# The memory stage's weights, identity and causal mask prepared inside the mixer's program

**Trace summary.** The page is one execution under the profiler, slowest core; times in us unless marked ns, Lnnn a source line. Parts: engine busy times, 40 slices in busy tenths (PEclk is TensorE's granted clock), DMA queues, the critical chain, the costliest instruction groups (busy, mean ns, idle before and its releaser), DMA issues. The chain is left out here.

```text
span 4678.4 us, 62466 instructions
## 1 busy us (share of the span) xinstructions
PE 4458.7 (95%) x20999; PEld 2205.9 (47%) x20999; DVE 4245.2 (91%) x12247; ACT 4115.0 (88%) x2831; POOL 290.6 (6%) x313
## 2 busy tenths in 40 slices
PE   8499999999999999999999999999999999978798
PEld 7344444444444444444444444444444444447454
DVE  7699999999999999999999999999999999857577
ACT  4299999999999999999999999999999999976111
POOL 0000000000000000000000000000000000000011
PEclk8599999999999999999999999999999999988899
DMA  8366666677766676667766766666766766620564
GB/s 217 85 160 161 156 164 166 158 167 167 171 160 155 159 172 157 154 159 185 165 155 160 172 160 156 156 163 168 167 162 157 176 155 159 153 55 1 202 235 174
DMA packets 230069, 739.69 MB, mean 158 GB/s; under 512 B 25537, under 2 KB 59666, under 8 KB 220402
## 3 DMA queue, kind: packets, MB, share of 16 engines
q1 hardware_dynamic: 205170, 649.17, 52.7%
q0 software_dynamic: 24320, 86.00, 11.2%
q10 hardware_dynamic: 256, 0.52, 0.1%
HBM read 698.89 MB, written 70.26 MB: 164 GB/s over the span
## 5 line engine op out<-in xcount | busy, mean ns | idle before, releaser
L939 PE MATMUL acc<-weight,table 128*128 128x512 f32 x7680 | 3389.2, 595 | 23.5 <-ACT weight L1024 23.4
L1068 DVE TENSOR_TENSOR weight<-tile_a,tile_b 128x2048 f32<-128x2048 f32 x960 | 2212.1, 2305 | 122.2 <-DMA tile_b<-sT_all 54.1
L939 PEld LDWEIGHTS acc<-weight,table 128*128 128x128 f32 x7680 | 1433.2, 190 | 1726.5 <-issue 1643.0
L1017 ACT ACTIVATE weight<-weight 128x2048 f32<-128x2048 f32 x960 | 1824.0, 1900 | 54.7 <-DVE weight L1068 52.4
L1024 ACT ACTIVATE weight<-weight 128x2048 f32<-128x2048 f32 x960 | 1820.8, 1897 | 0.0
L939 PE MATMUL acc<-moved,table 128*128 128x512 f32 x512 | 230.2, 592 | 0.0
L1870 DVE SCALAR_TENSOR_TENSOR gated<-ps_h,nb,gateB 128x1024 f32<-128x1024 f32 x128 | 158.5, 1279 | 76.4 <-PE ps_h L1722 66.1
L1081 DVE MATCH_REPLACE8 rest<-listed,sims 128x64 f32<-128x64 f32 x1024 | 207.9, 217 | 0.0
L1085 DVE MATCH_REPLACE8 rest<-listed,rest 128x64 f32<-128x64 f32 x1024 | 203.0, 212 | 0.0
L810 POOL DMA_DIRECT2D moved<-sT_all x128 | 107.6, 983 | 1045.1 <-DMA moved<-sT_all 1043.5
L1079 DVE MAX8 listed<-sims 128x8 f32<-128x64 f32 x1024 | 159.1, 219 | 9.2 <-PE sims L851 6.8
(11 more groups left out here) (229 smaller groups left out, 3419.1 us busy)
## 6 DMA issues: line engine op xcount, KB each, us to landing
tile_a<-sT_all SPq DMA_DIRECT2D x512, 512.0 KB, 8.0
tile_b<-sT_all SPq DMA_DIRECT2D x256, 512.0 KB, 8.2
moved<-sT_all SPq DMA_DIRECT2D x128, 512.0 KB, 7.5
moved<-sT_all POOLq DMA_DIRECT2D x128, 512.0 KB
gateB<-gates_dram SPq DMA_DIRECT2D x64, 1024.0 KB, 5.9
sT_all<-sT SPq DMA_DIRECT2D x64, 512.0 KB, 5.7
rdenB<-rows_all SPq DMA_DIRECT2D x64, 512.0 KB, 12.9
table_sorted<-in_table SPq DMA_DIRECT2D x16, 1024.0 KB, 11.9
```

What stands on the lines that cost most here:

```text
L939: last = mm(acc[u % 2][:, cc], table[:, jp, i, low, :], buffer(u, d)[:, low, cc], start=c == 0, stop=c == CHUNKS - 1)
L1017: a.activation(buffer(u, d)[:], buffer(u, d)[:], ACT.Prelu, alpha=STEEP).then_inc(q["bent"], 1)
L1068: v_.tensor_tensor(weight[n % RING][:], spread(tile_a[i % A_RING][:], 1, 2), tile_b[:, 2 * jp:2 * jp + 2], ALU.add).then_inc(q["sum_dve"], 1)
```

**Starting point.**

- time, median of 3 runs: 4693.88 us (4688.69 to 4700.74)
- the profiled execution: its own time, its span: 4680.19 us, 4678.4 us
- mean granted TensorE clock: 0.973
- busy, share of the span: PE 95%, DVE 91%, ACT 88%, PEld 47%, POOL 6%
- DMA: 739.69 MB, mean 158 GB/s

**Reference program.**

```python
# memory stage (x: 128 images, 64 tokens, 64 features)
q = (x @ Wq_pk).reshape(b, n, P, HEADS, DIM_KEY).transpose(2, 0, 1, 3, 4)
sim = jnp.einsum('pbnhd,pkhd->pbnhk', q, pk_keys)      # score_w = Wq_pk folded with pk_keys
scores, idx = jax.lax.top_k(sim, PK_TOPK)
...
q = (x @ Wq).reshape(b, n, HEADS, DIM) * DIM ** (-0.5)  # wq_all
k = jnp.einsum('bnhk,bnhkd->bnhd', kv_scores, keys_table[ind])
v = jnp.einsum('bnhk,bnhkd->bnhd', kv_scores, values_table[ind])
sim = jnp.einsum('bihd,bjhd->bhij', q, k)
causal = jnp.tril(jnp.ones((n, n), dtype=bool))         # causal
sim = jnp.where(causal, sim, neg)
attn = jax.nn.softmax(sim, axis=-1)
...
# the whole
h = _L0_tok_ref(x, L0_tok_W, L0_tok_b)
h = _layernorm(h + _L0_attn_ref(h, ...))                # the mixer
h = _layernorm(h + _L0_ffn_ref(h, ...))                 # the memory stage
h = _layernorm(h + _L1_attn_ref(h, ...))                # the recurrence
h = _layernorm(h + _L1_ffn_ref(h, ...))                 # the experts
```

**Modification.** The block between the mixer and the memory stage is gone. Its loads are issued at the head of the mixer's second program, ahead of the loads of token block 2; the mask is made there on GpSimd; TensorE multiplies projection and keys after `first(1)`, into the mixer's own PSUM tile `ps_T`, which is widened from 64 to 128 partitions for it; VectorE makes the splits and copies after `convolve(0)` and ahead of `scan(0)`. The first transposes into `ps_T` wait until its contents are read. The four results live in a scope around mixer and memory stage.

```diff
@@ -169,6 +169,12 @@
             self.row[name] = self.rowb[:, at:at + n]
             at += n
 
+    def memory_weights(self, front):
+        self.score_w = self.sb("score_w", [P, 2, HEADS, 2 * NK], F32R, front)
+        self.wq_all = self.sb("wq_all", [P, 2, HEADS * D], F32R, front)
+        self.causal = self.sb("causal", [P, SEQ], F32R, front)
+        self.ident_r = self.sb("ident_r", [P, P], F32R, front)
+
     def sb(self, name, shape, dt=F32, stack=None):
         return (stack or self.stack).enter_context(self.nc.sbuf_tensor(name, shape, dt))
 
@@ -182,8 +188,10 @@
 def program(nc, inputs, out):
     with ExitStack() as stack:
         core = Core(nc, stack, inputs)
-        mixer(core)
-        memory(core)
+        with ExitStack() as front:
+            core.memory_weights(front)
+            mixer(core)
+            memory(core)
         recurrent(core)
         experts(core, out)
     return nc
@@ -230,9 +238,14 @@
         local = [sb(f"local{i}", [E, BLK]) for i in range(2)]
         state = [sb(f"state{i}", [E, BLK]) for i in range(2)]
         norm = Norm(sb, "norm1")
+        wqp = sb("wqp", [KD, 2 * HEADS, 2, D])
+        keys = sb("keys", [KD, 2 * HEADS, NK])
+        wq_in = sb("wq_in", [P, HEADS * D])
+        causal2 = sb("causal2", [P, 2, SEQ])
+        score_w, wq_all, causal, ident_r = core.score_w, core.wq_all, core.causal, core.ident_r
         ps_small = core.ps("ps_small", [P, 512], scope)
         ps_first = core.ps("ps_first", [P, HALF], scope)
-        ps_T = core.ps("ps_T", [D, BLK], scope)
+        ps_T = core.ps("ps_T", [P, BLK], scope)
         ps_wide = core.ps("ps_wide", [E, BLK], scope)
         ps_out = core.ps("ps_out", [P, 2, HALF], scope)
 
@@ -261,6 +274,10 @@
         h1T_ps = core.sem("h1T_ps")
         h1_high = core.sem("h1_high")
         h1_stored = core.sem("h1_stored")
+        keys_in = core.sem("keys_in")
+        masks_made = core.sem("masks_made")
+        score_w_ps = core.sem("score_w_ps")
+        mem_prep = core.sem("mem_prep")
 
         def load_x(sp, b):
             sp.dma_start(X[b % 2][:].rearrange("p t j f -> p t (j f)"),
@@ -355,6 +372,10 @@
                     sp.dma_start(core.table_sorted.rearrange("p h j i l d -> p (h j i) l d")[a:P:A_ROWS, :, low, :],
                                  rows).then_inc(core.table_moved, 16)
 
+                for i in range(2):
+                    sp.dma_start(wqp[:, :, i, :], ins["wqpkT"]).then_inc(keys_in, 16)
+                    sp.dma_start(wq_in[i * D:(i + 1) * D, :], ins["wq"]).then_inc(keys_in, 16)
+                sp.dma_start(keys[:], ins["keysT"]).then_inc(keys_in, 16)
                 for b in range(NBLK):
                     if b + 2 < NBLK:
                         sp.wait_ge(first_ps, b + 1)
@@ -362,8 +383,25 @@
                     for n in range(2):
                         sort_table(2 * b + n)
 
+            @block.gpsimd
+            def _(pool):
+                pool.memset(causal2[:], 0.0).then_inc(masks_made, 1)
+                pool.wait_ge(masks_made, 1)
+                pool.affine_select(out=causal2[:], in_=causal2[:], compare_op=ALU.is_ge, fill=-BIG, base=0,
+                                   pattern=[[-SEQ, 2], [-1, SEQ]], channel_multiplier=1
+                                   ).then_inc(masks_made, 1)
+
             @block.tensor
             def _(pe):
+                def score_weights():
+                    pe.wait_ge(keys_in, 16 * 5)
+                    for h in range(HEADS):
+                        for p in range(2):
+                            last = nc.tensor.matmul(ps_T[:, (h * 2 + p) * NK:(h * 2 + p + 1) * NK],
+                                                    wqp[:, p * HEADS + h].rearrange("k a d -> k (a d)"),
+                                                    keys[:, p * HEADS + h, :], start=True, stop=True)
+                    last.then_inc(score_w_ps, 1)
+
                 def first(b):
                     pe.wait_ge(x_in[b % 2], 16 * (b // 2 + 1))
                     if b > 0:
@@ -407,14 +445,17 @@
                     pe.wait_ge(h1_ready, b + 1)
                     if b > 0:
                         pe.wait_ge(h1_stored, b)
+                    else:
+                        pe.wait_ge(mem_prep, 2)
                     hold(pe, core.passed)
                     for t in range(TILES):
-                        last = nc.tensor.transpose(ps_T[:, t * P:(t + 1) * P], H[:, b * TILES + t, :], ident[:])
+                        last = nc.tensor.transpose(ps_T[0:D, t * P:(t + 1) * P], H[:, b * TILES + t, :], ident[:])
                     last.then_inc(h1T_ps, 1)
 
                 first(0)
                 expand(0)
                 first(1)
+                score_weights()
                 for b in range(NBLK + 2):
                     if 0 <= b - 1 < NBLK:
                         project(b - 1)
@@ -463,7 +504,7 @@
 
                 def high(b):
                     act.wait_ge(h1T_ps, b + 1)
-                    nc.scalar.copy(hT[0:D, b * BLK:(b + 1) * BLK], ps_T[:]).then_inc(h1_high, 1)
+                    nc.scalar.copy(hT[0:D, b * BLK:(b + 1) * BLK], ps_T[0:D, :]).then_inc(h1_high, 1)
 
                 features(0)
                 gate(0)
@@ -532,11 +573,25 @@
 
                 def low(b):
                     dve.wait_ge(h1_high, b + 1)
-                    store_low(nc, hT, b, ps_T).then_inc(h1_stored, 1)
+                    store_low(nc, hT, b, ps_T[0:D, :]).then_inc(h1_stored, 1)
+
+                def memory_weights():
+                    m = Steps(dve, mem_prep)
+                    dve.wait_ge(score_w_ps, 1)
+                    split(nc, m, score_w[:].rearrange("p a h k -> p a (h k)"), ps_T[:])
+                    split(nc, m, wq_all, wq_in[:])
+                    m.did(nc.vector.tensor_copy(ident_r[:], ident[:]))
+                    dve.wait_ge(masks_made, 2)
+                    for i in range(2):
+                        hp = slice(i * SEQ, (i + 1) * SEQ)
+                        m.did(nc.vector.tensor_copy(causal[hp, :], causal2[hp, i, :]))
+                    m.settle()
 
                 for b in range(NBLK + 2):
                     if b < NBLK:
                         convolve(b)
+                    if b == 0:
+                        memory_weights()
                     if 0 <= b - 1 < NBLK:
                         center(b - 1)
                     if 0 <= b - 2 < NBLK:
@@ -558,16 +613,13 @@
             return core.sb(name, shape, dt, scope)
 
 
-        score_w = sb("score_w", [P, 2, HEADS, 2 * NK], F32R)
-        wq_all = sb("wq_all", [P, 2, HEADS * D], F32R)
-        causal = sb("causal", [P, SEQ], F32R)
-        ident_r = sb("ident_r", [P, P], F32R)
+        score_w, wq_all, causal, ident_r = core.score_w, core.wq_all, core.causal, core.ident_r
 
         acc = [core.ps(f"acc{i}", [P, BLK], scope) for i in range(2)]
         side = core.ps("side", [P, BLK], scope)
         sims = core.ps("sims", [P, TILES, 2 * NK], scope)
 
-        names = """keys_in masks_cleared masks_made score_w_ps mem_prep wo_in ones_made
+        names = """wo_in ones_made
             raw_ps sT_ready sT_out sims_ps sims_free mem_step exp_in exp_done thr_ready rden_ready
             rows_ps rows_ready rows_out thr_added rden_in q_ps q_ready
             sum_dve moved_in moved_sum bent w_ready w_used acc_scaled
@@ -577,59 +629,6 @@
         a_in = [core.sem(f"a_in{i}") for i in range(A_RING)]
         b_in = [core.sem(f"b_in{j}") for j in range(B_TILES)]
         table_in = [core.sem(f"table_in{i}") for i in range(QUARTERS)]
-
-
-        with ExitStack() as early_scope:
-            def early(name, shape, dt=F32):
-                return core.sb(name, shape, dt, early_scope)
-
-            wqp = early("wqp", [KD, 2 * HEADS, 2, D])
-            keys = early("keys", [KD, 2 * HEADS, NK])
-            wq_in = early("wq_in", [P, HEADS * D])
-            causal2 = early("causal2", [P, 2, SEQ])
-
-            with nc.Block() as block:
-                @block.sync
-                def _(sp):
-                    for i in range(2):
-                        sp.dma_start(wqp[:, :, i, :], ins["wqpkT"]).then_inc(q["keys_in"], 16)
-                        sp.dma_start(wq_in[i * D:(i + 1) * D, :], ins["wq"]).then_inc(q["keys_in"], 16)
-                    sp.dma_start(keys[:], ins["keysT"]).then_inc(q["keys_in"], 16)
-
-                @block.gpsimd
-                def _(pool):
-                    pool.memset(causal2[:], 0.0).then_inc(q["masks_cleared"], 1)
-                    pool.wait_ge(q["masks_cleared"], 1)
-
-                    pool.affine_select(out=causal2[:], in_=causal2[:], compare_op=ALU.is_ge, fill=-BIG, base=0,
-                                       pattern=[[-SEQ, 2], [-1, SEQ]], channel_multiplier=1
-                                       ).then_inc(q["masks_made"], 1)
-
-                @block.tensor
-                def _(pe):
-                    pe.wait_ge(q["keys_in"], 16 * 5)
-                    for h in range(HEADS):
```

(23 more changed lines are left out.)

**Forecast.** The prediction took the stretch between mixer and memory stage as bound by a serial chain of loads, short matmuls and VectorE work: 17.3 us removed, 3.5 added, 13.8 less on 4693.88 gives 4680, called 4681 for load delay, between 4671 and 4692.

**Outcome.** New time over old: 0.9964, so close to no change.

| | before | after |
|---|---|---|
| time, median of 10 runs | 4693.66 us (4686.73 to 4703.25) | 4680.97 us (4664.82 to 4690.11) |
| ratio to before | | 0.9964 (95% interval 0.9954 to 0.9974) |
| the profiled execution: its own time, its span | 4680.19 us, 4678.4 us | 4690.11 us, 4688.3 us |
| mean granted TensorE clock | 0.973 | 0.972 |
| DMA | 739.69 MB, mean 158 GB/s | 739.69 MB, mean 158 GB/s |

The time falls by 0.36%, between 0.26 and 0.46. The ratio comes from all the runs of both kernels and not from the two medians, whose quotient is 0.9973; so 17 us (12 to 22) are gained by the ratio and 12.7 by the medians. By the two traces alone the kernel would have become slower by 9.9 us. That is no contradiction: the trace before caught an execution 13 us under its median, and the trace after the slowest of the ten.

The account below looks back on a forecast made before the run.

Parts of the forecast that it names:

- What is removed: Between mixer and memory stage: 17.3 us, from the first load's issue at 154.26 us to the first matmul at 171.54, disappear.
- The matmuls are cheaper in the mixer: In the mixer's first block the short matmuls take 3.5 us at clock 1.00, instead of 7.08 us at 0.50.
- The scan of block 0: In the mixer's first block VectorE's scan starts near 33.0 us, 2.7 us later; at the low clock 5.9 us later.
- The mixer's price in all: Over the whole mixer the inserted work adds 3.5 us, in full, with little slack behind it to give them back.
- What follows moves forward with the first matmul: The memory stage's start-up is a chain, so all that follows should move forward with its first matmul.
- The strongest way to slower: In the mixer, late loads hold TensorE or its clock falls earlier and longer: some 24 us more, 4700 us; slower: 0.05.
- delay from the loads: In the mixer's first stretch, transfer engines already at share 1.10 may delay the loads, so 4681 us instead of 4680.
- How near the border: For the whole kernel, 0.27% less, just inside the 0.3% band; chances 0.42 faster, 0.53 within, 0.05 slower.

**Why the prediction was right, and which of its terms was not.**

The main cause of the measured outcome, 4693.66 to 4680.97 us by the medians and 17 us (12 to 22) less by the ratio of all runs, is that the serial program between mixer and memory stage left the path. Before, 17.55 us passed between the mixer's last VectorE instruction and the memory stage's first matmul; after, 0.32 us. Three runs carry this. With only the tiles placed as in the change, and the program kept, the kernel took 4691.77 us beside 4692.14, no difference. With only the loads and the mask moved, the first matmul came 5.6 us earlier and the time fell by 8 us (4 to 12). The changed kernel, compared a second time, gave 4678.62 beside 4693.18 us. Between traces whose mixers began alike (their first 64 matmuls took nearly the same time) the memory stage's first matmul moved by 14.2 us (171.54 to 157.30) and by 19.8 (175.47, with the tiles placed as in the change, to 155.66).

Point by point:

- **What is removed.** The prediction took 17.3 us, from the first load's issue to the memory stage's first matmul, as bare time. The two ends give 17.55 less 0.32, that is 17.2. It splits into 5.6 us until the loads are there, 7.1 of matmuls at a granted clock of 0.50, 4.0 of VectorE and 0.5 to the next program. The last of the loads was there 2.9 us after the start of its issue and 2.3 after its end (157.51). The Trainium skill, "DMA: Bandwidth & Descriptors", section "Anatomy of one DMA — SWDGE (gpsimd) path", has about 2.0 us fixed plus the bytes over 436 GB/s, from which 2.3 us is an estimate for the last load's 128 KB; the trace has it only if one counts from the issue's end, and 0.6 us more from its start. This load came from SyncE's queue and not from GpSimd's, so no run here tests that figure on its own path.
- **The matmuls are cheaper in the mixer.** Forecast 3.5 us at a clock of 1.00 instead of 7.08 at 0.50; measured 3.78, and 4.24 in the second trace, where the clock fell at their end. The scan of block 0 was to come 2.7 us later. Against kernels without this work whose first 64 matmuls took nearly the same time it did: 31.90 against 29.22 (2.7 us), and in the second trace 33.20 against 30.29 (2.9 us).
- **The mixer's price in all, the term that was mis-sized.** The prediction charged the full 3.5 us at the mixer's end, as it saw no slack that would give them back. One pair of traces bears that out: the mixer's last VectorE instruction started at 155.76 us in the second trace of the change instead of 152.77 before, 3.0 later. The other pair does not: with the arithmetic left out it started at 156.60 us and the memory stage's first matmul at 158.13; with it, in the first trace of the change, at 154.12 and 155.66, 2.5 us earlier. The mixer's length depends on which blocks the low stretches of the clock fall on: two traces of mixers with the same work, before and with the tiles placed otherwise, ended 3.85 us apart (152.77 and 156.62). Inserting 4 us of work moves the blocks against those stretches: the 60 matmuls from one block's projection on took 11.9 us without it and 7.5 with it. So the price was +3.0 us in one execution and -2.5 in another, not a fixed 3.5. Work of about twice the size was not given back: with the arithmetic done twice the scan of block 0 started 10.8 us later than in the second trace of the change (44.03 against 33.20), and the memory stage's first matmul 10.9 (168.15 against 157.30). With the measured ratio the whole gain is 17 us (12 to 22), and in the second comparison 15 (9 to 20), where 12.9 was forecast. That the median after, 4680.97 us, is the forecast 4681 almost to the digit is luck: the ten runs behind it spread over 25 us.
- **What follows moves forward with the first matmul.** The start-up chain does: the first product of weights and table started 15.9 us earlier (224.89 to 209.00), just as the first matmul. Behind it the traces can't confirm it. The 64 units took 3864.7 us before, 3882.0 in the first trace after and 3873.7 in the second; in the other kernels whose memory stage begins right behind the mixer's own last work (the arithmetic done twice, and left out) they took 3879.2 and 3878.3, and where VectorE's splits came just before the memory stage 3863.5 to 3867.2. That is four traces against four, and one execution each. Had the second trace's 9 us been lost in every run, the changed kernel could have gained only some 5 us, and it gained 15 to 17. This was not settled; what the traces do show of it stands below these points.
- **The strongest way to slower did not come.** This was that the small loads land late and hold TensorE, or that a longer low stretch of the clock makes the mixer some 24 us longer; the forecast had also set 1 us aside for delay from the loads, and none shows. The last load was there at 18.2 us, before TensorE asked for it: it began the short matmuls at 24.02 us, right behind the ones that had started at 19.98 and taken 4.11. A longer low stretch of the clock is real, but it costs a few us and falls in kernels with and without the change.
- **How near the border.** The prediction gave 0.53 to a change within 0.3% and 0.42 to more. The ratio is 0.9964, just beyond that line, and its interval holds the line. The forecast sat 1 us from that border, so neither outcome says much about it.

What the 9 to 17 us within the memory stage's units are, the traces show in part. Within the units TensorE was busy for 3835 to 3838 us in all eight, at a granted clock of 1.00, so neither its work nor its clock changed. What grew is its wait for `qT` from ScalarE: 27.4 us before, 44.3 in the first trace of the change (27.4 to 29.2 in the group of four that were quick, 35.9 to 44.3 in the other). In order: the windows of the units, then that wait (total us, times, longest us), each before and after.

```profile
296.00:4160.00 3864.00, 3834.96 (x17209) 1783.43 (x17208) 3663.14 (x11033) 3822.16 (x2382) 239.72 (x251) 1.00 0.68 161
```

```profile
280.00:4162.00 3882.00, 3836.79 (x17211) 1783.20 (x17209) 3662.24 (x11034) 3823.76 (x2382) 241.83 (x251) 1.00 0.69 160
```

```profile
PE sims L851 <- ACT qT L996: 27.4, 42, 1.8
```

```profile
PE sims L850 <- ACT qT L995: 44.3, 50, 1.8
```

Behind it stand VectorE's waits for the transfers of `tile_a` and `tile_b`, 103.9 us before and 126.9 after (103.9 to 113.0 against 115.8 to 126.9 in the two groups). That the transfers are the cause is argued from these waits and not tested, and why they came later was not settled.

Two times stay unexplained by the place of the memory stage's first matmul. With the arithmetic done twice the kernel took 4699.51 us, 7.4 over before by the medians, though that matmul started 3.4 us earlier than before; with it left out 4686.69, 7 to 8 us more than the change, of which its start explains 2.5. What the runs show for certain is the start of the memory stage; what each kernel loses behind it in all executions, they do not.

**What to carry to other kernels.**

A short program of loads, small matmuls and copies between two long stages costs its whole chain, however small its busy time: here 17 us, with 7 of matmuls at half the clock and 4 of VectorE in them. It is worth moving into the earlier stage, to a place where TensorE runs at the full clock and VectorE just has its inputs. The traces favour that place (-2.5 to 3.0 us paid there, 6.8 at the stage's very end); the timed runs could not tell it from the end, where the matmuls ran at half the clock (ratio 0.9973 with 0.9963 to 0.9983, against 0.9964 with 0.9954 to 0.9974). Don't charge such inserted work in full at the stage's end, nor count on slack: where the granted clock swings within the stage, work of 4 us moved its end by -2.5 to +3.0 us. And for an effect of 0.3%, one trace of each kernel misleads on the whole span; compare anchors, such as the first instruction of the next stage, in traces that began alike, and leave the total to many runs.

**What the runs showed of the hardware.**

TensorE's granted clock did not repeat from execution to execution: from 28 to 151 us it had a mean of 0.77 in the first trace of the change and 0.75 in the second. The first 64 matmuls of the mixer began at 12.77 to 12.79 us in every trace and took 5.28 to 5.37 us in four of them and 6.23 to 6.41 in four others, with and without the change alike. The Trainium skill, "TensorE: Matmul & The Clock Gate", section "What's actually happening", says of the activity window behind the clock that "it doesn't reset when your kernel starts". Two groups 0.9 to 1.1 us apart would fit that, but no run here shows it, as the profile gives a granted clock of 1.00 from 12 to 18 us in all eight traces. Here the clock was also low while TensorE had no pause, as in this window of the kernel before, 12.00 of 12 us busy at a mean of 0.60 (and 5.00 of 5 at 0.50 from 38 to 43 us):

```profile
33.00:45.00 12.00, 12.00 (x72) 10.38 (x72) 9.42 (x9) 3.86 (x4) 0.00 (x0) 0.60 1.08 289
```

The length of the part behind the memory stage's last unit goes with the granted clock there. In the eight traces it took 517.6 and 518.2 us where the clock from 4150 to 4400 us was 0.79, 520.3 at 0.77, 524.0 to 526.1 at 0.73 and 0.74, and 528.5 at 0.71. Before, then after:

```profile
4150.00:4400.00 250.00, 171.46 (x1381) 137.14 (x1381) 161.00 (x323) 109.17 (x259) 2.88 (x5) 0.79 0.15 53
```

```profile
4150.00:4400.00 250.00, 174.61 (x1347) 143.44 (x1344) 155.25 (x319) 110.97 (x260) 3.28 (x5) 0.73 0.12 42
```

So the 8.4 us that the traced execution after lost there go with the clock of that execution; the second trace of the same kernel had 0.79 and lost 0.6.
